# Window attention on one core: values written to DRAM twice in a skewed layout, a new block order in xn, and a branch hint on TensorE's loop

## The chip, the cores and the metric

The kernel runs on one core of a Trainium2 chip. The metric is the device time of one execution in microseconds; lower is better. The core has TensorE (PE, matrix multiply; PEld is its weight load), VectorE (DVE), ScalarE (ACT), GpSimd (POOL) and SyncE (SP, which here only issues DMAs), which run their own instruction streams and meet at semaphores.

## What is computed

The input x is 32 images of 256 channels by 56 x 56 pixels, in fp32. Each image is group-normalised (32 groups of 8 channels), and windowed attention is applied twice to the result:

```python
qk = einsum('bchw,oc->bohw', gn(x), qk_w)          # 512 outputs: q and k of 4 heads x 64
v  = relu(einsum('bchw,oc->bohw', gn(x), v_w))     # 256 outputs
part_c: windows of 7 x 7 neighbouring pixels        # "close", 64 windows of 49 tokens
part_r: pixels 8 apart in both directions form one window   # "dilated", again 64 of 49
attn = softmax(q k^T / 8);  o = attn v              # for each window and head
out = x + o_remote + o_close
```

A dilated window (i, j) holds the pixels (8a + i, 8b + j) for a, b in 0..6. So the same q, k and v are used twice, in two groupings of the pixels into windows.

## The kernel before

**Units and steps.** An image is two units, one for each half of the channels (two heads each). A unit is 8 steps of attention: 4 for the close windows, then 4 for the dilated ones; each step handles two rows of 8 windows for two heads. So an image is 16 steps (e = 0..15), and all engines walk through them. In a step TensorE computes the scores of attention step e (L474, 64 small matmuls), the q projection of one row of windows (L416 to L418), the product with the values for attention step e - 2 (`mix`, L506, 64 small matmuls), the k projection, the transposition of the probabilities of step e - 1 (`turn`, L486) and the v projection. The projections run ahead of the attention: `projected(e)` says that step e projects row (e - 3) mod 8 of the next unit, so the last row (7) of a unit is projected in its step 2 (and 10).

**Softmax.** DVE takes the maximum, subtracts it, sums and inverts (L671, L678, L684, L689), ACT exponentiates (L595), POOL multiplies (L790). DVE also turns the v projection out of PSUM through the relu into `vc` (L641), takes the statistics of the image after next (L647, `stats`) and adds the outcome to the residual `res` (L699, `add`). ACT writes the normalised x in fp16 to `xn_hi` (`x_part`, L584), POOL the rest of it to `xn_lo` (`low`, L784).

**How the values reach the dilated grouping.** q and k are regrouped by POOL inside SBUF (`relay`, L811). v has its tokens on partitions, so its regrouping goes through DRAM, all of it on SP's queue. `scatter` writes each row of windows of `vc` to `v_close` (2 DMAs, L317). When a unit's last row has landed, `move` copies `v_close` to `v_dil` inside DRAM, pixel by pixel of 512 B, with 14 DMAs (L335). When these have landed, `gather` reads the 8 rows of dilated windows to `vd` with 16 DMAs (L347). `mix` of the dilated steps waits for its row's gather (`s_in`).

**SP's order.** SP issues everything in the order in which `step` is written, and waits in that order too:

```python
if e % HALF == 3 and at.attends(e):
    move(at, e // HALF)
if e % HALF == 4 and at.attends(e):
    reached(s_move, ...)             # all 14 moves landed
    for j in range(HALF // 2):
        gather(at, e + j)
```

Step e of SP holds `scatter(e - 1)`, which waits for DVE's copy of the v projection of step e - 1. So what SP does in its step e comes at the earliest when TensorE begins step e. The other DMAs on the queue are the loads of x (`xin`, one chunk of 196 KB at a time, L305), the store of `res` (L357) and the next load of it (L352), 1568 KB each.

**The loop.** TensorE's program is written out for the first image; images 1 to 30 are a `Fori` loop of 30 rounds whose body is one image (all 16 steps, L541), and the last image is written out again. The other engines have their own loops of the same kind.

Of the kernel before, what the change touches and what calls it, by code (L numbers as in the profile page):

```python
# [37 lines left out]
F32 = mybir.dt.float32  # L38
F16 = mybir.dt.float16
ALU = mybir.AluOpType  # L40
# [24 lines left out]
MOVES = 14  # L65
DILATED = WS * (SIDE - 1) + NW * (WS - 1) + 1
# [9 lines left out]
def window_attention(nc, x, qk_wt, v_wt, eye, grp, out):  # L76
# [4 lines left out]
    v_close = nc.dram_tensor("v_close", (2, PIX * P), F32).ap()  # L81
    v_dil = nc.dram_tensor("v_dil", (2, NW * DILATED * P), F32).ap()

    ctx = ExitStack()
    with ctx:
# [72 lines left out]
        s_move = sem("s_move")  # L158
# [104 lines left out]
        def slotted(a, offset):  # L263
            return view(a, offset, [[SLOT, NW], [1, TOK]])
# [7 lines left out]
        def mixed(bank, dil):  # L272

            if dil:
                return view(bank, 0, [[SIDE // 2, 2 * WS], [1, SIDE // 2]])
            return view(bank, 0, [[WS, SIDE], [1, WS]])

        def residual(hp, dil, row, odd):
# [4 lines left out]
            return view(a, SIDE * WS * row + WS * odd, [[2 * WS, SIDE], [1, WS]])  # L283
# [10 lines left out]
        def _(sp):  # L294
# [13 lines left out]
            def scatter(at, e):  # L308
# [10 lines left out]
            def move(at, unit):  # L319

                for s in s_out:
                    reached(s, at.unit(unit, 64, 64))
                for s in s_in:
                    reached(s, at.unit(unit - 2, 32, 32))
                for w in range(NW):
                    for carry, lo, hi in ((0, 0, WS - w), (1, WS - w, WS)):
                        if lo == hi:
                            continue
                        a = v_close[unit % 2:unit % 2 + 1, :]
                        b = v_dil[unit % 2:unit % 2 + 1, :]  # L330
                        i = bass.AP(a.tensor, a.offset + P * ((GROUP + 1) * lo + w + (GROUP - WS) * carry),
                                    [[P * WS, SIDE], [P * (GROUP + 1), hi - lo], [1, P]])
                        o = bass.AP(b.tensor, b.offset + P * (DILATED * w + NW * lo),
                                    [[P * WS, SIDE], [P * NW, hi - lo], [1, P]])
                        sp.dma_start(o, i).then_inc(s_move, 16)  # L335

            def gather(at, e):

                unit, dil, rows = attended(e)
                for rr in range(2):  # L340
                    slot = rows[rr]
                    for odd in range(2):
                        b = v_dil[unit:unit + 1, :]
                        i = bass.AP(b.tensor, b.offset + P * (odd * DILATED + WS * rows[rr]),
                                    [[P * NW, TOK], [2 * DILATED * P, NW // 2], [1, P]])
# [13 lines left out]
            def step(at, e, source):  # L359
# [504 lines left out]
```

## Time and profile before

| | |
|---|---|
| median of 3 runs | 4092.21 us (4060.77 to 4093.78) |
| the profiled execution | 4117.03 us |
| its span, first to last instruction | 4115.2 us |
| mean granted clock of TensorE | 0.921 of full |
| TensorE busy (matmuls) | 3593.6 us, 87% |
| VectorE busy | 2783.5 us, 68% |
| ScalarE busy | 2039.0 us, 50% |
| GpSimd busy | 2075.4 us, 50% |
| share of the 16 DMA engines used by SP's queue | 47.8% |

A share is taken over the whole span. The span covers 32 images, so about 127 us each once the loop runs. The granted clock is the speed that TensorE was allowed: 1.00 is 2.4 GHz, 0.50 is 1.2 GHz.

### The profile page before, as it was taken

The page shows a single profiled execution, that of the slowest core. Times are in us where ns is not written, and L with a number is a line of the kernel's source. Part 1 is how long each engine was busy: PE and PEld are TensorE (multiplying, and loading weights), DVE is VectorE, ACT ScalarE, POOL GpSimd, SP SyncE. Part 2 cuts the span into 40 slices and gives each one's busy share as a digit, 9 for nine tenths or more (in the row PEclk, how much of TensorE's full clock was granted, in tenths as well). Part 3 has the DMA queues.
Part 4 walks back from the last instruction along what each step waited for, and adds up shares of the span by engine and source line. Part 5 has one row for each costly group of instructions (what it writes and reads, how often), then busy time and mean ns, then how long its engine had stood idle before and what let it go on. Part 6 is the DMA issues. An engine that isn't in the chain of part 4 may idle for free.

```text
span 4115.2 us, 209833 instructions
## 1 busy us (share of the span) xinstructions
PE 3593.6 (87%) x88192; PEld 2849.4 (69%) x88192; DVE 2783.5 (68%) x4344; ACT 2039.0 (50%) x3585; POOL 2075.4 (50%) x2887
## 2 busy tenths in 40 slices
PE   5989888898888988888988889888899888898887
PEld 4767667677676766767766767667677676776776
DVE  5767666676676766767766667666677666676666
ACT  4555444554445554455544455444555445554453
POOL 3545545455454554555544545545455455554553
PEclk9999989898899999999999999989999998998998
DMA  4554444544445454455454554544545445544454
GB/s 132 163 166 150 156 138 156 169 147 157 140 158 164 153 162 153 141 159 171 151 158 140 165 166 146 155 145 154 169 150 165 149 144 160 161 157 154 137 172 130
DMA packets 725066, 634.44 MB, mean 154 GB/s; under 512 B 37424, under 2 KB 707504, under 8 KB 707760
## 3 DMA queue, kind: packets, MB, share of 16 engines
q1 hardware_dynamic: 723312, 619.72, 47.8%
q8 instruction: 762, 12.48, 1.3%
q14 instruction: 160, 1.31, 0.1%
q10 hardware_dynamic: 832, 0.92, 0.1%
HBM read 414.97 MB, written 308.28 MB: 176 GB/s over the span
## 4 chain that ended last, share of the span: by engine, by line
PE 42%; SPq 20%; DMA 17%; issue 11%; DVE 5%; POOL 3%; ACT 2%; POOLq 0%; DVEq 0%; ACTq 0%
SPq L335 17%; PE ps_j L416 8%; PE ps_o L506 8%; PE ps_j L417 7%; PE ps_j L418 7%; PE ps_t L486 6%; DMA vd<-v_dil 6%; DMA v_dil<-v_close 6%; PE ps_s L474 5%; DMA v_close<-vc 5%; POOL qd L811 2%; SPq L347 1%; DVE res L699 1%; DVE sums L684 1%; POOL pr L790 1%
## 5 line engine op out<-in xcount | busy, mean ns | idle before, releaser
L790 POOL TENSOR_TENSOR pr<-ex,rsum 128x784 f32<-128x784 f32 x512 | 770.3, 1504 | 1791.6 <-DVE rsum L689 1709.6
L551 ACT ACTIVATE qc<-ps_j 128x392 f32<-128x392 f32 x1024 | 521.9, 510 | 923.5 <-PE ps_j L418 912.8
L699 DVE SCALAR_TENSOR_TENSOR res<-ps_o,inv_w,res 128x392 f32<-128x392 f32 x1024 | 593.2, 621 | 449.8 <-PE ps_o L506 437.6
L551 ACT ACTIVATE pt<-ps_t 128x392 f32<-128x392 f32 x1024 | 506.9, 495 | 780.1 <-PE ps_t L486 780.1
L811 POOL COPY qd<-qc 128x392 f32<-128x392 f32 (+6 forms) x1792 | 830.8, 589 | 0.0
L416 PE MATMUL ps_j<-xn_hi,w_hi 128*128 128x392 f16 x2048 | 730.0, 356 | 19.8 <-POOL xn_lo L784 18.4
L641 DVE TENSOR_SCALAR vc<-ps_j 128x512 f32<-128x512 f32 x512 | 353.8, 691 | 581.0 <-PE ps_j L418 577.6
L416 PE MATMUL ps_j<-w_hi,xn_hi 128*128 128x128 f16 x4096 | 730.7, 222 | 6.7 <-ACT qc L551 6.7
L417 PE MATMUL ps_j<-w_lo,xn_hi 128*128 128x128 f16 x4096 | 729.3, 222 | 0.0
L418 PE MATMUL ps_j<-w_hi,xn_lo 128*128 128x128 f16 x4096 | 727.9, 222 | 0.0
L417 PE MATMUL ps_j<-xn_lo,w_hi 128*128 128x392 f16 x2048 | 720.2, 352 | 0.0
L418 PE MATMUL ps_j<-xn_hi,w_lo 128*128 128x392 f16 x2048 | 719.1, 351 | 0.0
L595 ACT ACTIVATE ex<-ex,exp_scale 128x784 f32<-128x784 f32 x512 | 485.9, 949 | 329.9 <-DVE ex L678 329.4
L671 DVE TENSOR_REDUCE smax<-ps_s 128x16 f32<-128x784 f32 x512 | 492.1, 961 | 207.6 <-PE ps_s L474 206.6
L506 PE MATMUL ps_o<-pt,vd 49*64 49x49 f32 x16384 | 375.0, 244 | 256.4 <-DMA vd<-v_dil 233.0
L506 PEld LDWEIGHTS ps_o<-pt,vd 49*64 49x64 f32 x16384 | 331.4, 157 | 362.6 <-issue 361.6
L486 PE MATMUL ps_t<-unit_matrix,pr 128*128 128x128 f32 x4096 | 568.6, 285 | 2.3 <-POOL pr L790 2.3
L784 POOL TENSOR_TENSOR xn_lo<-xt,xn_hi 128x392 f16<-128x392 f32 x512 | 465.2, 909 | 204.7 <-ACT xn_hi L584 202.7
L486 PEld LDWEIGHTS ps_t<-unit_matrix,pr 128*128 128x128 f32 x4096 | 516.2, 149 | 67.8 <-issue 12.2
L678 DVE TENSOR_TENSOR ex<-ps_s,smax 128x784 f32<-128x784 f32 x512 | 498.9, 974 | 23.0
L684 DVE TENSOR_REDUCE sums<-ex 128x16 f32<-128x784 f32 x512 | 491.6, 960 | 2.0 <-ACT ex L595 2.0
L474 PE MATMUL ps_s<-qc 64*49 64x49 f32 x16384 | 281.8, 216 | 194.2 <-issue 193.4
(47 smaller groups left out, 4418.3 us busy)
## 6 DMA issues: line engine op xcount, KB each, us to landing
xin<-x_dram SPq DMA_DIRECT2D x527, 196.0 KB, 4.4
res<-x_dram SPq DMA_DIRECT2D x64, 1568.0 KB, 8.1
v_close<-vc SPq DMA_DIRECT2D x1024, 98.0 KB
vd<-v_dil SPq DMA_DIRECT2D x1024, 98.0 KB
out_dram<-res SPq DMA_DIRECT2D x64, 1568.0 KB, 6.9
v_dil<-v_close SPq DMA_DIRECT2D x128, 196.0 KB
v_dil<-v_close SPq DMA_DIRECT2D x128, 168.0 KB
v_dil<-v_close SPq DMA_DIRECT2D x128, 140.0 KB
```

Of the source, the lines that this page charges most:

```text
L335: sp.dma_start(o, i).then_inc(s_move, 16)
L416: mm(o, stat[0], mov[0], start=first, stop=False)
L417: mm(o, stat[0], mov[1], start=False, stop=False)
L418: return mm(o, stat[1], mov[0], start=False, stop=last)
L486: f = nc.tensor.transpose(ps_t[:, rr, o:o + P], pr[:, e % 2, n:n + 2, :], unit_matrix[:])
L506: f = mm(in_rows(ps_o[ch, odd, :], dil, rr, 2 * wh + jj), values[keys, 2 * wh + jj, ch], pt[keys, rr, t:t + TOK], start=True, stop=True)
L551: return nc.scalar.activation(o, i, ACT.Copy)
L678: V.tensor_tensor(ex[:, e % E_BUFFERS, :].rearrange("p (h w t) -> p h w t", h=2, t=TOK), score_bank(), smax[:, e % 2, :].rearrange("p (h w ...
L684: V.tensor_reduce(sums[:, e % 2, :], by_window(ex[:, e % E_BUFFERS, :]), axis=AX, op=ALU.add).then_inc(s_sum, 1)
L699: f = V.scalar_tensor_tensor(acc, mixed(ps_o[:, odd, :], dil), v_scale, acc, ALU.mult, ALU.add)
L790: G.tensor_tensor(out=view(pr[:, e % 2, :, :], 0, [[SLOT, 2 * NW], [1, TOK]]), in0=by_window(ex[:, e % E_BUFFERS, :]), in1=rsum[:, e % 2, ...
L811: f = G.tensor_copy(out=o, in_=i)
```

## The change

- **Values.** `v_close` and `v_dil` are gone, and `move` with them. `scatter` writes each row of windows twice to one tensor `v_wide`, 4 DMAs for a row in place of 2: two for the two halves of the partitions, each of them a second time at a place that is shifted (`again`). With the skew (17 blocks of 128 floats for a step of one pixel group) the pixels of one dilated window lie at one constant step, so that `gather` can read them with the three-dimensional pattern that it had. A window's four neighbours lie side by side, so a write's contiguous run is 512 floats (2 KB), or 384 in one of the four DMAs, where it was 128 floats (512 B).
- **SP's order.** `gather` is issued in step 3 (and 11) of SP, right behind the last scatter, and no longer in step 4 (12) behind the moves. The store and the load of `res` are issued two steps later each.
- **Block order in xn.** The 8 windows of a row stand in `xn_hi` and `xn_lo` as 0, 4, 1, 5, ... in place of 0, 1, 2, ..., so that partitions 0 to 48 of `vc` get windows 0 to 3 and partitions 64 to 112 windows 4 to 7. `x_part` on ACT, `low` on POOL, `tokens` on TensorE and the residual's add on DVE address accordingly. The count of elements is the same everywhere.
- **Branch hint.** TensorE's loop is made by `nc.Fori(..., hint_back_edge=True)`: a hint instruction at the top of each round names the branch at the round's end.

```diff
-MOVES = 14
-DILATED = WS * (SIDE - 1) + NW * (WS - 1) + 1
+SKEW = 17
+Y_STEP = WS * SKEW
+B_STEP = NW * SKEW - 1
+WIDE = Y_STEP * (SIDE - 1) + B_STEP * (2 * WS - 1) + NW
...
+            w = w if dil else NW // 2 * (w % 2) + w // 2
...
-                reached(s_out[r % 4], at.unit(unit, 64, 32 * (r // 4)))
-                for odd in range(2):
-                    a = view(v_close[unit % 2:unit % 2 + 1, :], odd * GROUP * P + r * TOK * P, [])
-                    o = bass.AP(a.tensor, a.offset, [[P, TOK], [2 * GROUP * P, NW // 2], [1, P]])
-                    i = vc[SLOT * odd:SLOT * odd + TOK, r, :, :]
-                    sp.dma_start(o, i).then_inc(s_out[r % 4], 16)
+                reached(s_out[r % 4], at.unit(unit, 128, 64 * (r // 4)))
+                if r == 0:
+                    for s in s_in:
+                        reached(s, at.unit(unit - 2, 32, 32))
+                for side in range(2):
+                    for again in range(2):
+                        lo = 1 if again and not side else 0
+                        n = P * (NW // 2 - lo)
+                        a = v_wide[unit % 2:unit % 2 + 1, :]
+                        at_f = Y_STEP * WS * r + NW // 2 * side + lo + again * (WS * B_STEP - 1)
+                        o = bass.AP(a.tensor, a.offset + P * at_f, [[P * Y_STEP, WS], [P * B_STEP, WS], [1, n]])
+                        i = vc[SLOT * side:SLOT * side + TOK, r, lo:, :]
+                        sp.dma_start(o, i).then_inc(s_out[r % 4], 16)
...
-                    i = bass.AP(b.tensor, b.offset + P * (odd * DILATED + WS * rows[rr]),
-                                [[P * NW, TOK], [2 * DILATED * P, NW // 2], [1, P]])
+                    i = bass.AP(a.tensor, a.offset + P * (Y_STEP * rows[rr] + B_STEP * odd),
+                                [[P * (B_STEP + 1), TOK], [2 * B_STEP * P, NW // 2], [1, P]])
...
                 if e % HALF == 3 and at.attends(e):
-                    move(at, e // HALF)
-                if e % HALF == 4 and at.attends(e):
-                    reached(s_move, at.unit(e // HALF, 16 * MOVES, 16 * MOVES))
-                    reached(s_mix, at.row(e - 5, 1))
+                    reached(s_mix, at.row(e - 4, 1))
                     for j in range(HALF // 2):
-                        gather(at, e + j)
-                if e == 2 and at.attends(-1):
+                        gather(at, e + 1 + j)
+                if e == 4 and at.attends(-1):
                     residual_out(at, -1, at.it - 1, 1)
-                if e == 4 and at.attends(-1):
+                if e == 6 and at.attends(-1):
                     residual_in(at, 0, at.it, 1)
-                if e == 10:
+                if e == 12:
                     residual_out(at, 7, at.it, 0)
-                if e == 12 and at.projects(STEPS - 1):
+                if e == 14 and at.projects(STEPS - 1):
                     residual_in(at, 1, at.it + 1, 0)
...
-            with pe.Fori(1, images - 1) as it:
+            with nc.Fori(1, images - 1, engines=(mybir.EngineType.PE,), hint_back_edge=True) as it:
...
-                nc.scalar.activation(view(xn_hi[:, t, :], r * XROW, [[SLOT, NW], [WS, WS], [1, WS]]), blocks(t, r), ACT.Identity,
-                                     bias=norm[:, 1, t:t + 1], scale=norm[:, 0, t:t + 1]).then_inc(s_xhi, 1)
+                i = view(xin[:, t, :], GROUP * r, [[SIDE // 2, 2], [WS, NW // 2], [SIDE, WS], [1, WS]])
+                o = view(xn_hi[:, t, :], r * XROW, [[SLOT, 2], [2 * SLOT, NW // 2], [WS, WS], [1, WS]])
+                nc.scalar.activation(o, i, ACT.Identity, bias=norm[:, 1, t:t + 1], scale=norm[:, 0, t:t + 1]).then_inc(s_xhi, 1)
```

SP's rows in the loop from the scatter of a unit's row 6 on (steps 2 to 4), before. `v_close` is the plain copy of v, `v_dil` the regrouped one:

```order
L317 DMA v_close<-vc 49x4x128 [waits s_vout,s_out2]
L317 DMA v_close<-vc 49x4x128
L357 ISA [waits s_add]
L357 DMA out_dram<-res 128x3136
L204 REGISTER_ALU
L317 DMA v_close<-vc 49x4x128 [waits s_vout,s_out3]
...
L335 DMA v_dil<-v_close 56x7x128 [waits s_in0,s_in1,s_in2,s_in3,s_in4,s_in5,s_in6,s_in7]
...
L317 DMA v_close<-vc 49x4x128 [waits s_vout,s_out0]
...
L204 REGISTER_ALU [waits s_move]
L347 DMA vd<-v_dil 49x4x128 [waits s_mix]
L347 DMA vd<-v_dil 49x4x128 x15
L352 ISA [waits s_store1]
```

The same place after:

```order
L327 DMA v_wide<-vc 7x7x512 [waits s_vout,s_out3]
L327 DMA v_wide<-vc 7x7x384
L327 DMA v_wide<-vc 7x7x512 x2
L204 REGISTER_ALU
L204 REGISTER_ALU [waits s_mix]
L341 DMA vd<-v_wide 49x4x128 [waits s_out0,s_out1,s_out2,s_out3]
L341 DMA vd<-v_wide 49x4x128 x3
...
L204 REGISTER_ALU
L327 DMA v_wide<-vc 7x7x512 [waits s_vout,s_out0,s_in0,s_in1,s_in2,s_in3,s_in4,s_in5,s_in6,s_in7]
L327 DMA v_wide<-vc 7x7x384
L327 DMA v_wide<-vc 7x7x512 x2
L351 ISA [waits s_add]
```

The 14 rows of `v_dil` are gone, the gathers stand ahead of the next unit's first scatter, and the store of `res` stands behind them where it stood before the last scatter.

SP's rows a little further in the loop (steps 4 and 5), before. `xin` is a chunk of the image after next, `res` the next load of the residual:

```order
L352 DMA res<-x_dram 128x3136
L204 REGISTER_ALU
L204 REGISTER_ALU [waits s_xhi]
L305 ISA [waits s_load0]
L305 DMA xin<-x_dram 128x392
L204 REGISTER_ALU
L305 ISA [waits s_xhi,s_load1]
L305 DMA xin<-x_dram 128x392
```

The same place after, from the store in step 4 to the load in step 6:

```order
L351 DMA out_dram<-res 128x3136
L204 REGISTER_ALU
L204 REGISTER_ALU [waits s_xhi]
L308 ISA [waits s_load0]
L308 DMA xin<-x_dram 128x392
...
L327 DMA v_wide<-vc 7x7x512 [waits s_vout,s_out2]
L327 DMA v_wide<-vc 7x7x384
L327 DMA v_wide<-vc 7x7x512 x2
L346 ISA [waits s_store1]
L346 DMA res<-x_dram 128x3136
```

Ahead of the first chunk stands now the store of `res`, and its load comes behind the second pair of chunks.

## Rows read from the trace of the kernel before

**Rows 1.** The page, part 1: busy time of each engine.

```profile
span 4115.2 us, 209833 instructions
...
PE 3593.6 (87%) x88192; PEld 2849.4 (69%) x88192; DVE 2783.5 (68%) x4344; ACT 2039.0 (50%) x3585; POOL 2075.4 (50%) x2887
```

**Rows 2.** The page, part 4: the chain that ended last, by engine.

```profile
PE 42%; SPq 20%; DMA 17%; issue 11%; DVE 5%; POOL 3%; ACT 2%; POOLq 0%; DVEq 0%; ACTq 0%
```

**Rows 3.** Waits of the whole span: who waited for whom, total us, times, longest.

```profile
PE ps_o L506 <- DMA vd<-v_dil: 233.0, 120, 11.0
...
PE ps_s L474 <- issue: 193.4, 87, 5.4
...
PE ps_o L506 <- issue: 35.3, 50, 4.0
```

**Rows 4.** TensorE's timeline over a loop edge: start, us, instruction, idle before it.

```profile
1074.13 1.58 PE L474 MATMUL ps_s<-qc 64*49 64x49 f32 x62 [4.25 <-issue]
1077.03 0.32 PE L474 MATMUL ps_s<-qc 64*49 64x49 f32 x2 [1.32 <-issue]
...
1079.35 1.96 PE L506 MATMUL ps_o<-pt,vd 49*64 49x49 f32 x64
...
1085.45 0.98 PE L474 MATMUL ps_s<-qc 64*49 64x49 f32 x64
...
1087.49 1.15 PE L506 MATMUL ps_o<-pt,vd 49*64 49x49 f32 x64
```

**Rows 5.** Windows, TensorE's steps 1, 6, 14, 15, 0, then 4, 8, 9.

```profile
sum 187.36, PE 187.36 PEld 150.92 DVE 179.61 ACT 75.92 POOL 147.75; mean PE 6.46 PEld 5.20 DVE 6.19 ACT 2.62 POOL 5.09
...
347.48:360.09 12.61, 9.61 (x175) 7.55 (x173) 4.93 (x7) 6.34 (x12) 4.19 (x5) 0.73 0.57 160
...
sum 329.83, PE 250.65 PEld 194.05 DVE 142.89 ACT 165.82 POOL 116.81; mean PE 8.64 PEld 6.69 DVE 4.93 ACT 5.72 POOL 4.03
...
sum 401.26, PE 269.12 PEld 209.03 DVE 153.73 ACT 129.10 POOL 93.56; mean PE 9.28 PEld 7.21 DVE 5.30 ACT 4.45 POOL 3.23
...
sum 305.91, PE 188.73 PEld 151.08 DVE 212.58 ACT 128.40 POOL 159.79; mean PE 6.51 PEld 5.21 DVE 7.33 ACT 4.43 POOL 5.51
...
430.34:441.17 10.83, 8.65 (x172) 6.36 (x173) 4.24 (x6) 2.62 (x5) 1.09 (x2) 0.68 0.29 82
...
sum 321.53, PE 273.87 PEld 200.26 DVE 122.85 ACT 76.06 POOL 56.86; mean PE 9.44 PEld 6.91 DVE 4.24 ACT 2.62 POOL 1.96
...
sum 635.50, PE 584.76 PEld 465.29 DVE 453.54 ACT 359.10 POOL 459.89; mean PE 6.72 PEld 5.35 DVE 5.21 ACT 4.13 POOL 5.29
```

A window runs from the first score matmul of a step to that of the next, in images 2 to 30 of 0 to 31: 29 windows for one step, 87 for the last row. A row of one window gives its length, the busy time of PE, PEld, DVE, ACT and POOL, the granted clock, the busy share of the 16 DMA engines and GB/s. The two rows of one window are of step 6 and of step 0.

**Rows 6.** SP's timeline, steps 3 to 6 of one image: start, us until the last issue.

```profile
1099.38 2.00 SPq L317 DMA_DIRECT2D v_close<-vc  x2
1103.85 11.45 SPq L335 DMA_DIRECT2D v_dil<-v_close  x14
1115.58 0.76 SPq L317 DMA_DIRECT2D v_close<-vc  x2
1118.42 9.41 SPq L347 DMA_DIRECT2D vd<-v_dil  x16
```

**Rows 7.** TensorE's timeline in step 6 of the same image.

```profile
1123.81 0.95 PE L506 MATMUL ps_o<-pt,vd 49*64 49x49 f32 x32 [1.32 <-DMA vd<-v_dil]
```

**Rows 8.** The page, part 2: DMA packets of the whole span by size.

```profile
DMA packets 725066, 634.44 MB, mean 154 GB/s; under 512 B 37424, under 2 KB 707504, under 8 KB 707760
```

**Rows 9.** Windows: gathers alone, then the load of res with two chunks of x.

```profile
1246.00:1250.00 4.00, 2.09 (x59) 1.32 (x55) 1.95 (x2) 2.69 (x5) 1.82 (x2) 1.00 0.44 127
1256.50:1260.50 4.00, 4.00 (x87) 2.98 (x86) 3.74 (x5) 2.62 (x6) 1.41 (x2) 1.00 1.00 353
```

**Rows 10.** VectorE's timeline at the begin of a step 8.

```profile
1263.56 0.57 DVE L647 BATCH_NORM_STATS2 bn<-xin 128x6 f32<-128x392 f32 x1 [0.98 <-DMA xin<-x_dram]
```

**Rows 11.** Groups by line: busy us, mean ns of one, idle before.

```profile
L699 DVE SCALAR_TENSOR_TENSOR res<-ps_o,inv_w,res 128x392 f32<-128x392 f32 x1024 | 593.2, 621 | 449.8 <-PE ps_o L506 437.6
...
L784 POOL TENSOR_TENSOR xn_lo<-xt,xn_hi 128x392 f16<-128x392 f32 x512 | 465.2, 909 | 204.7 <-ACT xn_hi L584 202.7
```

More of the change, by code:

```diff
@@ L263, in slotted, with by_half @@
         def slotted(a, offset):
-            return view(a, offset, [[SLOT, NW], [1, TOK]])
+            return view(a, offset, [[SLOT, 2], [2 * SLOT, NW // 2], [1, TOK]])
+        def by_half(a):
+            return view(a, 0, [[GROUP // 2, 2], [TOK, NW // 2], [1, TOK]])
         def in_rows(bank, dil, rr, wp):
@@ L282, in residual @@
                 return view(a, SIDE * row + odd, [[SIDE * NW // 2, 2 * WS], [2, SIDE // 2]])
-            return view(a, SIDE * WS * row + WS * odd, [[2 * WS, SIDE], [1, WS]])
+            return view(a, SIDE * WS * row + SIDE // 2 * odd, [[SIDE, 2 * WS], [1, SIDE // 2]])
         def unwritten(a):
@@ L311, in scatter @@
                 reached(s_vout, at.proj(e))
-                reached(s_out[r % 4], at.unit(unit, 64, 32 * (r // 4)))
-                for odd in range(2):
-                    a = view(v_close[unit % 2:unit % 2 + 1, :], odd * GROUP * P + r * TOK * P, [])
-                    o = bass.AP(a.tensor, a.offset, [[P, TOK], [2 * GROUP * P, NW // 2], [1, P]])
-                    i = vc[SLOT * odd:SLOT * odd + TOK, r, :, :]
-                    sp.dma_start(o, i).then_inc(s_out[r % 4], 16)
[L319 to L335, printed above, removed]
@@ L337, in gather @@
             def gather(at, e):
                 unit, dil, rows = attended(e)
+                for s in s_out:
+                    reached(s, at.unit(unit, 128, 128))
                 for rr in range(2):
@@ L342, in gather @@
                     for odd in range(2):
-                        b = v_dil[unit:unit + 1, :]
-                        i = bass.AP(b.tensor, b.offset + P * (odd * DILATED + WS * rows[rr]),
-                                    [[P * NW, TOK], [2 * DILATED * P, NW // 2], [1, P]])
+                        a = v_wide[unit:unit + 1, :]
+                        i = bass.AP(a.tensor, a.offset + P * (Y_STEP * rows[rr] + B_STEP * odd),
+                                    [[P * (B_STEP + 1), TOK], [2 * B_STEP * P, NW // 2], [1, P]])
                         o = vd[SLOT * odd:SLOT * odd + TOK, slot, :, :]
@@ L638, in v_part @@
                 need(dve, s_mix, at.row(HALF * before + r // 2, r % 2))
-                need(dve, s_out[r % 4], at.unit(before, 64, 32 * (r // 4) + 32))
+                need(dve, s_out[r % 4], at.unit(before, 128, 64 * (r // 4) + 64))
                 dve.wait_ge(s_v, at.proj(e))
@@ L698, in add @@
                     acc = residual(hp, dil, rows[0], odd)
-                    f = V.scalar_tensor_tensor(acc, mixed(ps_o[:, odd, :], dil), v_scale, acc, ALU.mult, ALU.add)
+                    f = V.scalar_tensor_tensor(acc, mixed(ps_o[:, odd, :]), v_scale, acc, ALU.mult, ALU.add)
                 f.then_inc(s_add, 1)
@@ L783, in low @@
                 pool.wait_ge(s_xhi, at.chunk(1, k))
-                G.tensor_tensor(out=slotted(xn_lo[:, t, :], r * XROW), in0=by_window(xt[:, k % XT_BUFFERS, :]),
+                G.tensor_tensor(out=slotted(xn_lo[:, t, :], r * XROW), in0=by_half(xt[:, k % XT_BUFFERS, :]),
                                 in1=slotted(xn_hi[:, t, :], r * XROW), op=ALU.subtract).then_inc(s_xlo, 1)
```

10 lines of the change are left out of this document (3 added, 7 removed).

## The prediction

> **What bounds the kernel now.** I read the busy times first. TensorE is busy for 87% of the span, the next engine for 68% [rows 1]. The chain that ended last spends 42% of the span on PE, but 20% on SP's queue, 17% on DMAs and 11% on "issue", time in which PE waits for nothing that the profile shows [rows 2]. So TensorE is the bound, with holes in it. The waits name the holes: 233.0 us before `mix` for the gather of v, and 193.4 us and 35.3 us of "issue" before scores and `mix` [rows 3]. These make only 462 us; a third part shows in the timeline. After a hole the same 64 matmuls of `mix` take 1.96 us where they otherwise take 1.15 us [rows 4]: the granted clock has fallen to its lower level, 1.2 GHz. With a mean clock of 0.921 that costs (1 - 0.921) x 4115 = 325 us over the span.
>
> The table by step puts it in places [rows 5]. An undisturbed step takes 187.36 / 29 = 6.46 us, with PE busy all of it. Sixteen of them make 103.4 us, while an image takes 127. The excess, a mean over 29 images:
> - steps 6 and 14, where `mix` waits for the gather: 329.83 + 401.26 - 2 x 187.36 = 356.4, **12.29 us an image**, clock included (one window shows 0.73).
> - the end of step 15 and step 0, the loop's edge: 28 of the 29 windows of step 15 hold an edge (the last ends the loop), (305.91 - 187.36) / 28 = 4.23; step 0 gives (321.53 - 187.36) / 29 = 4.63. Together **8.86 us an edge**, 29 edges.
> - steps 4, 8 and 9: 635.50 - 3 x 187.36 = 73.4, **2.53 us an image**, at full clock.
>
> The rest is about 0.4 us in step 3 for the statistics' matmuls.
>
> **The wait for the gather.** SP's timeline shows its cause [rows 6]. In step 3 SP issues the last scatter from 1099.4 on, the scatter lands, the 14 moves are issued one by one over 11.45 us, land in their turn, and the first gather goes out at 1118.42; step 4's scatter, which SP must pass too, costs little. `mix` stands waiting in step 6, and its second half, due at 1122.5, starts at 1123.81 after 1.32 us of hole [rows 7]. After the change the gather goes out when the last scatter has landed, which is when the moves began: 1103.85. It is 14.6 us earlier. The unit's last scatter is four DMAs now; the two took 2.0 us to issue, so I add 1 to 2 us for issue and as much for landing. The first gather, which took 1123.8 - 1118.4 = 5.4 us until the last of what `mix` needed had landed, is then complete at about 1104 + 3 + 5.4 = 1112.6, with that half of `mix` due at 1122.5: some 10 us to spare. Later rows have another step each. The wait goes, and the clock stretch that it causes goes with it: 12.29 x 31 = **381 us** (the first image has less of it).
>
> **Does the queue behind it hold?** The 16 gathers took 9.41 us to issue [rows 6]. Behind them now wait the next unit's first scatter, the store of `res`, two chunks of x and the load of `res`. None is needed soon: the scatter for the next gather 8 steps later, the load of `res` by the add of step 10 (or 2), some four steps after it can start. The nearest is the first chunk of x, which `stats` needs in step 8, ahead of that step's maximum. DVE waited 0.98 us for it before [rows 10], off PE's path, with a load of `res` just ahead of it; now a store of the same size is ahead, and both go out some 8 us earlier. So zero, with a rival for it below.
>
> **Bytes on the engines.** While gathers run alone, the 16 DMA engines are 0.44 busy at 127 GB/s; loads with 128 rows fill all 16, 1.00 at 353 GB/s [rows 9]. 0.44 x 16 is seven engines: a DMA with 49 rows runs on seven. The new scatter (7 x 7 x 512) will do so too, I take it. In a unit the gathers move 1.606 MB: 12.6 us. The scatters move 8 x (3 x 100,352 + 75,264 B) = 3.01 MB, at between 127 GB/s and 353 x 7/16 = 154 GB/s, so 19.5 to 23.7 us, where they took 12.6. x and `res` move 4.8 MB at 353 GB/s: 13.6 us. The seven engines carry 46 to 50 us in a unit, before it was 12.6 + 12.6 + 6.3 (moves, on twice as many engines if these have 56 rows over 14) + 13.6 = 45. The unit shrinks from half an image of 127.2 us, 63.6, to about 55 us. That is 83 to 91% against 71%: the load is not saved, only moved, but each part has slack. I take zero and keep the price of overload for a rival.
>
> The Trainium skill, page "DMA: Bandwidth & Descriptors", section "Why a DMA increments its semaphore by 16 and not by 1", says that the engine count is the largest number up to 16 that divides the outermost sizes of both sides. By it 49 rows give 7, 56 rows give 14, and the new outer size 7 gives 7. The trace agrees for 49 with its 0.44; no row shows a DMA with outer size 7 against 49.
>
> **The branch hint.** At the loop's edge PE idles 4.25 us, runs 62 matmuls, idles 1.32 us more, and goes on at the low clock until the next step [rows 4]. The trace has no hinted edge, so I bound it. At best all of 8.86 x 29 = 257 us goes. At worst nothing (the hint costs an instruction a round). I read the two holes as two pieces of the program that arrive one after the other: the second came only 1.32 + 1.58 = 2.9 us after the first began to run. A hint that brings the first piece early need not bring the second. So I take away 4.23 us of step 15 whole, and leave in step 0 the second hole and one short low-clock stretch, 1.5 + 1.9 = 3.4 us of the 4.63. Gain 8.86 - 3.4 = 5.46, x 29 = **158 us**, nearer to the upper bound since the first hole is the direct object of the hint.
>
> The Trainium skill, page "Runtime: NRT & Kernel Launch", section "Instruction fetch mechanics", says that code comes in blocks of 256 instructions, the next one while the current runs, and that a taken branch out of that window waits for its target's block. The trace agrees on the wait (4.25 us). The page knows no remedy; by it alone the term of 158 us would be 0.
>
> **The other holes.** The 2.53 us in steps 4, 8 and 9 are "issue" at the same place in every image, so instruction fetch in my reading. In steps 8 and 9 SP was catching up with x and scatters after its jam; now the jam is smaller, but gathers run in steps 4 and 12. Bounds: all gone (-78 us), doubled (+78). I take no change.
>
> **Block order in xn.** The counts stay. `low` costs 909 ns and `add` 621 ns [rows 11]; both have patterns with one dimension more, or longer runs, and POOL and DVE have room: in step 1 DVE is busy 6.19 of 6.46 us [rows 5], the fullest step, so 0.1 us more on each of its instructions would show there (about +0.3 us a step in three steps, +30 us). Less than nothing is possible too, with runs of 28 for runs of 7, but off the path. TensorE's reads of `xn` have one dimension more; I take 0.
>
> **Sum.** On the profiled execution: 4117 - 381 - 158 = 3578. It lies 25 us above the median, so **3553**; I forecast 3550.
>
> **Rivals.**
> 1. The hint removes the whole edge: both holes and the low clock. For: the second hole may only follow from the first. Against: its separate 1.32 us. 3550 - 99 = 3451.
> 2. The hint does nothing. For: no edge in the trace was ever cheap. 3550 + 158 = 3708. If the gather's wait also stayed, the change would not do what it says; 14.6 us of lead against a wait of some 3 makes that very unlikely.
> 3. The wait for v turns into another: the first chunks of x, queued behind gathers, scatter and store, hold up `stats` in step 8, and with it the maximum and the next scores. If late by 5 us, some 3 us of hole and a short low-clock stretch of 1.7 us: 4.7 x 31 = 146. 3696. For: DVE waited there already [rows 10]. Against: the issue is earlier.
> 4. Slower than before: the seven engines saturate. Writes of 2 KB far apart in DRAM are in no row. If they ran at half the gathers' rate, 64 GB/s, scatters took 47 us and a unit 47 + 12.6 + 13.6 = 73 us, an image 147 in place of 127: 4092 + 20 x 32 = 4730. It decides against the change from 3.01 MB / (63.6 - 26.2) us = 80 GB/s downward. Against: large packets moved faster than small ones [rows 9].
>
> **Chances.** The forecast, 3490 to 3610: 50%. Rival 1: 18%. Rival 2: 9%. Rival 3: 14%. Rival 4 or a like overload: 3%. The last 6%: fetch holes all gone together with rival 1 (3373), or grown. The range must hold 8 in 10: the forecast, rival 1 and rival 3, so 3430 to 3700. A measurement of this kernel tells about 1% (its three runs differ by 0.8%). Faster by over 1%: 0.96; within 1%: 0.01; slower: 0.03.
>
> **What would show it.** No wait of `mix` for `vd` beyond a few us in total; steps 6 and 14 at 6.4 us at clock 1.00; the first gather issued about 6 us into step 3; 725,066 packets [rows 8] down to some 418,000 (200,704 of the moves gone, the scatters' halved, and their counters); mean clock about 0.97. Step 15 near 6.5 us and step 0 near 9.9 us for my reading of the hint, 6.5 for rival 1, both over 10 for rival 2. A wait of DVE for `xin` over 3 us in step 8 would mean rival 3, scatters landing after 5 us and more rival 4. I would be wrong altogether if undisturbed steps were longer than 6.46 us, since every term stands on that floor.

## The result

The changed kernel takes 3764.55 us (3752.29 to 3775.89) against 4079.52 us before on the same chip: ratio 0.923, 95% interval 0.917 to 0.929. Measured again later it was 3765.82 us, ratio 0.918 (0.915 to 0.922). It is clearly faster, as forecast, but 215 us short of the forecast of 3550 and above the range of 3430 to 3700.

The changed kernel's page, parts 1, 2 and 4, against [rows 1, 2, 8]:

```profile
span 3761.9 us, 210637 instructions
...
PE 3465.2 (92%) x88192; PEld 2757.7 (73%) x88192; DVE 2783.0 (74%) x4344; ACT 2038.8 (54%) x3585; POOL 2074.0 (55%) x2887
...
DMA packets 418468, 619.97 MB, mean 165 GB/s; under 512 B 32049, under 2 KB 325809, under 8 KB 401329
...
PE 91%; issue 7%; DVE 1%; ACT 0%; DMA 0%; POOL 0%; POOLq 0%; SPq 0%; DVEq 0%; ACTq 0%
```

SP's queue and the DMAs have left the chain (20% and 17% before, 0% now); "issue" has stayed, 7% after 11%. The waits of the changed kernel, against [rows 3]:

```profile
PE ps_s L465 <- issue: 138.2, 67, 6.8
PE ps_o L497 <- issue: 86.3, 84, 3.7
PE ps_j L409 <- issue: 10.4, 7, 2.7
```

There is no row of PE waiting for `vd` any more (233.0 us before). The issue waits before `mix` rose from 35.3 to 86.3 us. The table by step says where. The same windows as in [rows 5] (29 images; the sums of steps 1, 6, 14, 15, 0, 9, and of 4, 8 and 9 together):

```profile
sum 205.11, PE 193.48 PEld 153.52 DVE 179.94 ACT 76.86 POOL 163.76; mean PE 6.67 PEld 5.29 DVE 6.20 ACT 2.65 POOL 5.65
...
sum 186.35, PE 186.35 PEld 149.90 DVE 142.87 ACT 151.70 POOL 96.31; mean PE 6.43 PEld 5.17 DVE 4.93 ACT 5.23 POOL 3.32
...
sum 186.33, PE 186.33 PEld 149.94 DVE 153.76 ACT 116.02 POOL 69.97; mean PE 6.43 PEld 5.17 DVE 5.30 ACT 4.00 POOL 2.41
...
sum 257.70, PE 213.67 PEld 169.11 DVE 161.33 ACT 129.41 POOL 86.58; mean PE 7.37 PEld 5.83 DVE 5.56 ACT 4.46 POOL 2.99
...
sum 355.77, PE 247.31 PEld 183.55 DVE 176.15 ACT 89.65 POOL 155.69; mean PE 8.53 PEld 6.33 DVE 6.07 ACT 3.09 POOL 5.37
...
sum 262.69, PE 216.18 PEld 168.94 DVE 156.07 ACT 119.07 POOL 221.50; mean PE 7.45 PEld 5.83 DVE 5.38 ACT 4.11 POOL 7.64
...
sum 653.58, PE 598.90 PEld 474.89 DVE 453.19 ACT 362.12 POOL 467.73; mean PE 6.88 PEld 5.46 DVE 5.21 ACT 4.16 POOL 5.38
```

Divide each sum by 29. Steps 6 and 14 are undisturbed, 6.43 us each. Step 15 fell from 10.55 to 8.89 us, step 0 rose from 11.09 to 12.27, so the two steps at the loop's edge took 21.64 us together then and take 21.15 us now. Step 9 is the dearest of the middle at 9.06 us.

TensorE's timeline over a loop edge of the changed kernel, against [rows 4]:

```profile
2367.43 0.99 PE L465 MATMUL ps_s<-qc 64*49 64x49 f32 x62
...
2372.69 0.40 PE L465 MATMUL ps_s<-qc 64*49 64x49 f32 x2 [4.28 <-issue]
...
2375.10 1.57 PE L497 MATMUL ps_o<-pt,vd 49*64 49x49 f32 x64
```

The 62 matmuls at the head start without a hole; it was 4.25 us. But the hole behind them, 1.32 us before, is 4.28 us, and the low clock follows it as it did. The first hole has gone, and the second has grown by 3.0 us.

SP's timeline of the changed kernel around that edge, and in an image where TensorE's second hole was short:

```profile
2360.74 3.16 SPq L327 DMA_DIRECT2D v_wide<-vc  x4
2364.18 0.35 SPq L346 DMA_DIRECT2D res<-x_dram  x1
...
1219.86 0.35 SPq L346 DMA_DIRECT2D res<-x_dram  x1
```

The load of `res` (1568 KB) went out 3.3 us ahead of the loop's head at 2367.43, and the hole is 4.28 us. In the other image the head came at 1218.07, the load after it, and the hole is half:

```profile
1221.18 0.30 PE L465 MATMUL ps_s<-qc 64*49 64x49 f32 x2 [2.14 <-issue]
```

That gave the theory. **Theory A:** "issue" is TensorE waiting for its own code, which comes by DMA; it comes late when the 1568 KB transfers of `res` are under way, and the change moved these to where the code is needed. **Theory B:** the hint itself disturbs the order in which code blocks come, and moves a hole rather than removing it.

Counting TensorE's instructions in the trace from the loop's head puts the holes of the changed kernel at 124, 3196, 3453 and 5500: the first, and then 12, 13 and 21 times 256 further on (within one). Before, they were at 126, 1661, 2941 and 3453, and at the branch. In images 2 to 30 of both kernels every hole named "issue" of over 0.3 us (113 before, 127 in the changed kernel) stands at the loop's head or within ten instructions of such a place (some records are missing from a trace). So the code comes in blocks of 256 instructions, and the loop's first block holds just 124 to 126 of the loop's instructions, 0.99 us of work at the full clock.

### The profile page after: what moved, and what is told of

It reads as the page before. It is cut to its first block, busy times and chain, and to the rows that moved or that the text cites. A ratio compares the mean times of both kernels' runs of the same rounds, so it can differ in the third digit from the quotient of the medians.

```text
span 3761.9 us, 210637 instructions
## 1 busy us (share of the span) xinstructions
PE 3465.2 (92%) x88192; PEld 2757.7 (73%) x88192; DVE 2783.0 (74%) x4344; ACT 2038.8 (54%) x3585; POOL 2074.0 (55%) x2887
## 2 busy tenths in 40 slices
DMA packets 418468, 619.97 MB, mean 165 GB/s; under 512 B 32049, under 2 KB 325809, under 8 KB 401329
## 4 chain that ended last, share of the span: by engine, by line
PE 91%; issue 7%; DVE 1%; ACT 0%; DMA 0%; POOL 0%; POOLq 0%; SPq 0%; DVEq 0%; ACTq 0%
PE ps_j L407 19%; PE ps_o L497 16%; PE ps_j L409 16%; PE ps_j L408 16%; PE ps_s L465 13%; PE ps_t L477 12%; DMA xin<-x_dram 0%; PE ps_s L444 0%; ACT xt L568 0%; POOL pr L782 0%; ACT xn_hi L577 0%; DVE bn L639 0%; PE ps_s L448 0%; DVE ext L732 0%; DVE ex L670 0%
## 5 line engine op out<-in xcount | busy, mean ns | idle before, releaser
L407 PE MATMUL ps_j<-xn_hi,w_hi 128*128 128x392 f16 x2048 | 710.1, 347 | 18.6 <-POOL xn_lo L776 17.5
L407 PE MATMUL ps_j<-w_hi,xn_hi 128*128 128x128 f16 x4096 | 719.4, 220 | 7.1 <-ACT qc L542 7.1
L408 PE MATMUL ps_j<-w_lo,xn_hi 128*128 128x128 f16 x4096 | 718.9, 220 | 0.0
L409 PE MATMUL ps_j<-xn_hi,w_lo 128*128 128x392 f16 x2048 | 698.9, 341 | 10.4 <-issue 10.4
L408 PE MATMUL ps_j<-xn_lo,w_hi 128*128 128x392 f16 x2048 | 698.9, 341 | 0.0
L477 PE MATMUL ps_t<-unit_matrix,pr 128*128 128x128 f32 x4096 | 543.8, 277 | 5.5 <-POOL pr L782 5.4
L477 PEld LDWEIGHTS ps_t<-unit_matrix,pr 128*128 128x128 f32 x4096 | 491.0, 143 | 64.1 <-POOL pr L782 6.4
L497 PEld LDWEIGHTS ps_o<-pt,vd 49*64 49x64 f32 x16384 | 301.6, 144 | 178.1 <-issue 177.4
L497 PE MATMUL ps_o<-pt,vd 49*64 49x49 f32 x16384 | 343.0, 230 | 79.1 <-issue 78.1
L407 PEld LDWEIGHTS ps_j<-w_hi,xn_hi 128*128 128x128 f16 x4096 | 406.3, 99 | 7.9 <-ACT qc L542 7.5
```

The source lines that it names most:

```text
L407: mm(o, stat[0], mov[0], start=first, stop=False)
L408: mm(o, stat[0], mov[1], start=False, stop=False)
L409: return mm(o, stat[1], mov[0], start=False, stop=last)
L477: f = nc.tensor.transpose(ps_t[:, rr, o:o + P], pr[:, e % 2, n:n + 2, :], unit_matrix[:])
L497: f = mm(in_rows(ps_o[ch, odd, :], dil, rr, 2 * wh + jj), values[keys, 2 * wh + jj, ch], pt[keys, rr, t:t + TOK], start=True, stop=True)
```

## The experiments

Of each kernel the table gives the device time, the ratio to before with its interval where there is one, and TensorE's steps 15 and 0 (mean of 29 images; 6.46 undisturbed). The kernel before was run beside each group: its medians were 4103.61 us beside the runs a to d, 4088.68 beside e, g and h, 4100.87 beside i, 4098.56 beside j. Beside e, g and h three of its seven executions took 4026 to 4069 us and four 4089 to 4091; the ratios of that group are taken to the three, which makes them larger and wider than the others.

| kernel | us | ratio | step 15 | step 0 |
|---|---|---|---|---|
| before | 4079.52 | | 10.55 | 11.09 |
| changed | 3764.55 | 0.923 (0.917 to 0.929) | 8.89 | 12.27 |
| b_hintonly | 4041.06 | 0.987 (0.980 to 0.993) | 8.02 | 11.15 |
| a_nohint | 3927.58 | none | 13.89 | 11.74 |
| c_resback | 3698.36 | 0.904 (0.897 to 0.910) | 8.40 | 10.46 |
| d_ressplit | 3864.82 | 0.942 (0.936 to 0.948) | 6.88 | 10.57 |
| h_smallres | 3518.45 | 0.871 (0.863 to 0.879) | 6.75 | 9.79 |
| e_head96 | 3711.32 | 0.917 (0.908 to 0.927) | 9.21 | 11.13 |
| g_back_head96 | 3598.34 | 0.891 (0.882 to 0.900) | 8.45 | 7.54 |
| g_back_head64 | 3625.23 | 0.897 (0.888 to 0.906) | 10.89 | 7.07 |
| i_spread96 | 3633.26 | 0.886 (0.884 to 0.887) | 7.21 | 7.81 |
| i_nohint96 | 3649.47 | 0.891 (0.887 to 0.896) | 10.88 | 8.19 |
| j_after (changed) | 3765.82 | 0.918 (0.915 to 0.922) | 8.78 | 12.53 |
| j_best (as g_back_head96) | 3608.05 | 0.880 (0.878 to 0.883) | 8.84 | 7.55 |

**The hint taken out of the changed kernel.**

```diff
-            with nc.Fori(1, images - 1, engines=(mybir.EngineType.PE,), hint_back_edge=True) as it:
+            with pe.Fori(1, images - 1) as it:
```

> The changed kernel without its branch hint, all else as changed. After the change the wait for the gathers is gone (steps 6 and 14 at 6.42 us), but holes named issue stand in step 0 (mean 12.27 us), step 9 (9.06) and step 15 (8.89). Theory A (traffic): these holes are late code blocks, held up by the store and the load of res, whose packets of 12.5 KB use the same DMA engines; the hint has taken away only the hole of 4.2 us at the branch. Then without the hint the hole in the middle of step 15 stays, one of 4 us at the branch comes back, and the time is 3765 + 29 x 4.2 = 3885. Theory B (order of fetches): the hint itself brings the hole in the middle of step 15 and lengthens the one in step 0, since the hinted block is fetched in the place of the next one. Then without it steps 15 and 0 are as before the change (10.6 and 11.1 us), against 8.9 and 12.3 with it: 3780.

3927.58 us median, but its four executions were 3937.98, 3743.8, 3940.85 and 3917.18, so no ratio is given and the hint's price can't be read from it. Its profiled execution (3937.98 us) does tell where the holes stand. TensorE's timeline there, end of a step 15 and the next step 0:

```profile
2605.24 0.91 PE L497 MATMUL ps_o<-pt,vd 49*64 49x49 f32 x38 [2.08 <-issue]
...
2614.86 1.58 PE L465 MATMUL ps_s<-qc 64*49 64x49 f32 x62 [5.37 <-issue]
...
2618.22 0.32 PE L465 MATMUL ps_s<-qc 64*49 64x49 f32 x2 [1.78 <-issue]
```

The hole in the middle of step 15 (first row) stands there without the hint too, so the hint doesn't make it: against theory B in that point. The hole at the branch is back, 4.6 us in the mean of 29 edges where the changed kernel has 0.3. Another point looks like theory B: the second hole, in step 0, is 2.4 us in the mean here and 3.7 with the hint. But the load of `res` is further on at the loop's head here: it lands 2.1 us after the head in the mean, and in the changed kernel, where it went out ahead of the head (20 edges of 29), 6.3 us after it. So theory A allows for this too. Steps 15 and 0 together are 25.6 us in this execution, 4.5 more than in the changed kernel. It is one of the three long ones, though, and the short one, 3743.8 us, lies below the changed kernel itself. Why it was 5% shorter was not found, so the price of the hint in this layout stays open.

**The hint alone, on the kernel before.**

```diff
-            with pe.Fori(1, images - 1) as it:
+            with nc.Fori(1, images - 1, engines=(mybir.EngineType.PE,), hint_back_edge=True) as it:
```

> The kernel before with the hint alone (4080 without). Theory A: the hole at the branch goes (4.2 us of step 15), the second in step 0 stays near 1.5 us, no hole in the middle of step 15: 4080 - 29 x 4.2 = 3958, or 3910 if the shorter hole also spares one low-clock stretch. Theory B: the hole moves into the middle of step 15 and into step 0, nothing or little is gained: 4060 to 4080.

4041.06, between the two forecasts: theory A's 3958 is missed, B's 4060 too. Against the 4103.61 us beside it that is 63 us saved, where A had 122 and B 20 at most. Step 15 gave back 2.5 us of its 4.1, step 0 nothing. So the hint makes the head come sooner, but still 1.6 us late in the mean of 29 edges (0.4 to 2.9), and the second block's hole doesn't shrink: it goes from 1.6 to 2.2 us. The hint is worth 2.5 us an edge here, about 1%, with an interval of 0.980 to 0.993.

**The transfers of res back to SP's steps 2, 4, 10 and 12.**

```diff
-                if e == 4 and at.attends(-1):
+                if e == 2 and at.attends(-1):
                     residual_out(at, -1, at.it - 1, 1)
-                if e == 6 and at.attends(-1):
+                if e == 4 and at.attends(-1):
                     residual_in(at, 0, at.it, 1)
-                if e == 12:
+                if e == 10:
                     residual_out(at, 7, at.it, 0)
-                if e == 14 and at.projects(STEPS - 1):
+                if e == 12 and at.projects(STEPS - 1):
                     residual_in(at, 1, at.it + 1, 0)
```

> The changed kernel with the store and the load of res issued in SP's steps 2, 4, 10 and 12 as before the change, in place of 4, 6, 12 and 14. Theory A: the load no longer runs over the loop's edge, the hole in step 0 shrinks from about 4.5 us to 2 with less low clock, and the one in step 15 goes or moves a step ahead: about 5 us an image, 3765 - 150 = 3615. Theory B: no difference, 3765, within 30.

3698.36: theory A's sign, half its size. Step 9 went from 9.06 to 6.66 and step 0 from 12.27 to 10.46, but steps 7, 11 and 12 took 2.7 us of it back (7.50, 7.73 and 7.16, from 6.78, 6.47 and 6.42), since the same transfers now pass other block starts. This part of the change cost 66 us.

**Smaller packets for res.**

```diff
-                sp.dma_start(res[:, t, :], x_d[source, t]).then_inc(s_res[t], 16)
+                for g in range(NW):
+                    c = slice(GROUP * g, GROUP * (g + 1))
+                    sp.dma_start(res[:, t, c], x_d[source, t, :, c]).then_inc(s_res[t], 16)
```

(the store likewise, and the waits for 128 in place of 16)

> The changed kernel with each store and load of res cut into 8 DMAs of 392 columns, so that its packets have 1568 B in place of 12,544 B; same places, same bytes. Theory A, if the size of the packets is what holds up a code block: step 9 and step 15 near 6.5 us, step 0 near 9 us: 3765 - (2.6 + 2.4 + 3.3) x 30 = 3515. Theory A, if the amount of traffic is what counts: no difference. Theory B: step 9 alone, 3765 - 78 = 3690.

3864.82, slower than the changed kernel, and yet the holes in question went: step 9 is 7.12 us and step 15 6.88. The loss has another cause, and it is rival 3 of the prediction. VectorE's waits in this kernel:

```profile
DVE bn L643 <- DMA xin<-x_dram: 260.9, 72, 8.7
PE ps_s L469 <- ACT qc L546: 245.4, 30, 11.4
```

(14.1 us in the changed kernel for the first row; the second, TensorE's, has no counterpart there.) The 28 more issues of an image make SP's queue late, the chunks of x come late, and DVE waits for them. At the end of step 2 TensorE waits 8.4 us in each image for ACT's `qc`: step 2 is 15.07 us. I read the two waits, about equal in sum, as one chain; what lies between them is not shown. Part of the relief in steps 9 and 15 may come from the queue's shift too, so this run alone does not separate size from amount.

**Most of the traffic of res left out.** Its loads and stores in the loop move 392 of 3136 columns; the rest of the output is not written.

```diff
-                sp.dma_start(res[:, t, :], x_d[source, t]).then_inc(s_res[t], 16)
+                n = PIX if isinstance(source, int) and source == 0 else GROUP
+                sp.dma_start(res[:, t, 0:n], x_d[source, t, :, 0:n]).then_inc(s_res[t], 16)
...
-                sp.dma_start(out_d[target, t], res[:, t, :]).then_inc(s_store[t], 16)
+                sp.dma_start(out_d[target, t, :, 0:GROUP], res[:, t, 0:GROUP]).then_inc(s_store[t], 16)
```

> The changed kernel, but the stores and loads of res in the loop move one eighth of it (392 of 3136 columns); the rest of the output is left out, so this is no version of the kernel, only a measurement of what that traffic costs. Theory A (code blocks are late because of the traffic of res): steps 9 and 15 fall to near 6.5 us, step 0 to about 8.5, since there a hole of some 2 us stays that comes from the loop's first piece of only 126 instructions: 3765 - 31 x (2.6 + 2.4 + 3.7) = 3495. Theory B (the hint's order of fetches): step 9 alone, 3690.

3518.45 against theory A's 3495 and theory B's 3690. Windows of steps 9, 15 and 0 of this kernel (29 each):

```profile
sum 194.63, PE 192.58 PEld 154.10 DVE 153.80 ACT 116.18 POOL 194.63; mean PE 6.64 PEld 5.31 DVE 5.30 ACT 4.01 POOL 6.71
...
sum 195.68, PE 188.41 PEld 150.83 DVE 160.35 ACT 124.68 POOL 78.54; mean PE 6.50 PEld 5.20 DVE 5.53 ACT 4.30 POOL 2.71
...
sum 283.97, PE 223.09 PEld 171.97 DVE 176.64 ACT 95.18 POOL 160.08; mean PE 7.69 PEld 5.93 DVE 6.09 ACT 3.28 POOL 5.52
```

That is 6.71, 6.75 and 9.79 us: with the hint in place, the holes in steps 9 and 15 all but vanish with that traffic. This is theory A's forecast and excludes theory B's. What stays is step 0, with a hole of 2.1 us.

**The code's own packets.** The traces hold the packets that fetch code, on a queue of their own, so theory A can be seen at work. The queue of TensorE's code, in the kernel before and in the changed one:

```profile
q8 instruction: 762, 12.48, 1.3%
...
q8 instruction: 734, 12.03, 1.3%
```

A packet has 16.4 KB. I take q8 for TensorE's, since 22 blocks of 256 instructions an image make some 700 packets, and since TensorE goes on 1.4 us after one has landed (median of the 127 holes of the changed kernel; 1.5 us of the 113 before). Now the two loop edges shown above. The DMA view of the changed kernel for the first 0.93 us behind the head, first where the load of `res` was issued after the head (1218.07), then where it had gone out 3.3 us ahead of it (2367.43):

```profile
q1 hardware_dynamic: 70, 0.12, 36.7%
q8 instruction: 1, 0.02, 9.6%
...
q1 hardware_dynamic: 27, 0.34, 95.0%
```

In the first the packet starts 0.3 us behind the head and the hole is 2.14 us. In the second the 16 engines are 95% busy with data, the packet starts only at 2370.30, 2.9 us behind the head, lands at 2371.23, and TensorE goes on at 2372.69: the hole of 4.28 us. So it is in all 29 images. Where the load went out ahead of the head (20 of them), the packet starts 3.1 us behind it, the hole is 4.5 us and step 0 takes 13.4 us, in the mean; in the other 9 it is 0.6, 2.1 and 9.7 us. With the traffic of `res` cut to an eighth (h_smallres) the packet starts 0.6 us behind the head. So the growth of this hole is the late packet, and the packet is late behind the load of `res`. It shows also why a hole stays with no such load about: 0.3 us until the packet starts, 0.9 us for it and 1.4 us behind it are 2.6 us, against 0.99 us of work, which leaves the 1.6 us of the kernel before.

**The loop's head at another slot of its code block.**

```diff
-            with nc.Fori(1, images - 1, engines=(mybir.EngineType.PE,), hint_back_edge=True) as it:
+            with nc.Fori(1, images - 1, engines=(mybir.EngineType.PE,), hint_back_edge=True,
+                         head_slot={mybir.EngineType.PE: 96}) as it:
```

> The changed kernel with the head of TensorE's loop loaded at slot 96 of a code block of 256 instructions; it stood at slot 130 or so (the holes came 124 instructions into the loop and every 256 from there). The loop's first piece is then 160 instructions in place of 126, and its last 125 in place of 158. Theory A with the fetch started at the branch: the hole in step 0 is shorter by the time of 34 more instructions, about 1.1 us, and some rounds lose the low clock: 3765 - 29 x 1.5 = 3720. If the hinted block comes late for want of time in the last piece, a hole at the branch grows by 0.8 us instead, and the time is 3765 within 30.

3711.32, near the 3720 of theory A, but not all from where it was forecast: step 0 gave 1.1 us (11.13), and step 9 another 1.4 (7.69, from 9.06), since the block starts of the middle moved too. The holes moved to 158, 2462 and 2718 instructions, which confirms the count of 256. The ratio, 0.917 (0.908 to 0.927), doesn't separate this kernel from the changed one (0.918 and 0.923); the times do (3699 to 3724 us against 3735 to 3779, in all executions), if the chips, which are not the same, are alike.

Both edits together, at slot 96:

> The store and load of res back in their places of before the change (3698), and the loop's head at slot 96. Theory A: in this layout the hole in step 0 is 1.7 us, of which 1.1 go, and with it most of the low clock there: step 0 from 10.5 to 8 us, 3698 - 29 x 2.5 = 3625. Theory B: 3698.

3598.34, better than the 3625 that was expected. Its windows of steps 15 and 0:

```profile
sum 245.14, PE 198.54 PEld 158.28 DVE 173.43 ACT 133.13 POOL 96.95; mean PE 6.85 PEld 5.46 DVE 5.98 ACT 4.59 POOL 3.34
...
sum 218.55, PE 201.65 PEld 159.23 DVE 161.19 ACT 86.98 POOL 131.62; mean PE 6.95 PEld 5.49 DVE 5.56 ACT 3.00 POOL 4.54
```

Step 0 is 7.54 us, 5 us below the changed kernel. The two edits save 166 us together and 66 and 53 alone, so they help each other: a short hole also spares the low clock. From c_resback to this kernel the hole in step 0 shrank by 1.6 us (2.15 to 0.52), the step by 2.9, and its mean granted clock rose from 0.83 to 0.97.

And at slot 64:

> As the one before, with the head at slot 64: first piece 192 instructions, last piece 93. The first hole goes wholly by theory A (step 0 near 6.9), but the last piece leaves only 2.6 us for the hinted block, so a hole of about 0.5 us at the branch: 3698 - 29 x 3 = 3610. If the hinted block is only asked for in the last piece and takes 4 us, the hole at the branch is 1.5 us and the time as at slot 96 or above it.

3625.23 against 3610. Step 0 is 7.07, near the 6.9 expected, and step 15 is 10.89. The forecast hole at the branch is small (over 0.3 us in 8 of 29 images); the holes stand at the last block's start, 5566 instructions in, in all 29 images, 2.4 us in the mean. So the two ends of the loop trade against each other. Why the last block comes that late at this slot was not shown.

**Finer pieces of res, spread over the steps, at slot 96.** In `step`:

```diff
...
+                if e in (2, 4) and at.attends(-1):
+                    residual_out(at, -1, at.it - 1, 1, (e - 2, e - 1))
+                if e in (6, 7) and at.attends(-1):
+                    residual_in(at, 0, at.it, 1, (2 * e - 12, 2 * e - 11))
...
```

> Head at slot 96, and each store and load of res as four DMAs of 784 columns (packets of 3136 B), two of them in a step: stores in SP's steps 2 and 4 (10 and 12), loads in 6 and 7 (14 and 15). Same bytes as all others. Theory A: with the whole transfers the steps 7, 12 and 15 keep 1.2, 1.4 and 2.0 us of late code (whole image 110.1 us against 103.8 undisturbed). If it is the burst that holds a code block up, half of these 4.6 us goes: 3598 - 31 x 2.3 = 3527. If it is the amount, nothing: 3598. If SP's queue falls behind for the 12 more issues a unit, as with 8 pieces, a load of res comes late and step 2 or 10 grows: over 3650.

3633.26, neither 3527 nor 3598. Steps 7 and 15 did fall (6.44 and 7.21 us), but steps 1, 2 and 10 rose to 7.57, 8.15 and 7.66. The waits name what holds up step 2:

```profile
DVE bn L644 <- DMA xin<-x_dram: 62.7, 36, 8.8
PE ps_s L469 <- ACT qc L547: 41.3, 27, 7.1
```

The same two waits as in d_ressplit, smaller: SP's queue runs late again. It is the third of the outcomes named, in a mild form. In steps 1 and 10 the holes are named "issue" (0.7 us in each of 29 images, 1.1 us in 18 of them): there the pieces of `res` pass block starts that were free before.

**The hint's price in the best layout** (g_back_head96 without it):

> The kernel g_back_head96 (3598) without the hint, head slot and places of res the same. It prices the hint where the second hole is gone. Theory A (the hint takes away the hole at the branch and nothing else, and the low clock that follows it): step 15 grows by 4.2 us and step 0 by up to 3.5 us of low clock: 3598 + 29 x (4.2 to 7.7) = 3720 to 3820. Theory B (the hint only moves the hole): 3598 within 30.

3649.47, so the hint is worth 51 us against the 3598 of g_back_head96, not the 120 to 220 expected; against the tighter repetition below (ratio 0.880, 0.878 to 0.883) it is 41 us, and the intervals don't overlap. Step 15 grew by 2.4 us, not 4.2, and step 0 by 0.7. Both theories missed the size: the hint removes a hole, as A has it, but without it the hole at the branch is 3.0 us in the mean (2.6 to 3.5), not 4.2, and with it 0.8 us of hole stays.

**The changed kernel and the best one on one chip.**

> The changed kernel itself once more, on the same chip as the next one, so that the two can be compared directly: 3765, ratio 0.92 to before.

> The changed kernel with the transfers of res back in their places and the loop's head at slot 96, again. By theory A it keeps its gain of 4 to 5% over the changed kernel on the same chip: 3600, ratio 0.88 to before. By theory B both are equal.

3765.82 us, ratio 0.918 (0.915 to 0.922), and 3608.05 us, ratio 0.880 (0.878 to 0.883). The version with the transfers in their old places and the head at slot 96 beats the changed kernel by 4.2%. Its page:

```profile
span 3605.2 us, 210638 instructions
...
PE 3394.8 (94%) x88192; PEld 2715.7 (75%) x88192; DVE 2781.1 (77%) x4344; ACT 2040.8 (57%) x3585; POOL 2073.0 (58%) x2887
```

## Why the prediction was wrong

**The wait for the gather: right.** 12.29 us an image were forecast from steps 6 and 14; measured (329.83 + 401.26 - 186.35 - 186.33) / 29 = 12.36. The lead over the need held. SP's timeline of the changed kernel, against [rows 6]:

```profile
2399.65 9.11 SPq L341 DMA_DIRECT2D vd<-v_wide  x16
```

Step 3 began at 2392.9 there, so the gathers go out 6.8 us into it ("about 6").

**The branch hint: the step that failed.** The prediction took "5.46 x 29 = 158 us" for it, "nearer to the upper bound since the first hole is the direct object of the hint". Measured in the changed kernel, steps 15 and 0 together went from 21.64 to 21.15 us: 0.5 us an edge, 5.0 short. With the transfers of `res` in their old places (c_resback) they are 18.86 us, a gain of 2.8 us. So 2.7 of the 5.0 us are the hint's own term, mis-sized, and 2.3 are the shift of `res` below. The hint's term had two parts. "I take away 4.23 us of step 15 whole": the hint alone took 2.5 us (b_hintonly), since the hinted head still came 1.6 us late. And 1.2 of the 4.63 us of step 0, as one low-clock stretch spared: the hint alone took nothing there, since the second hole stayed (1.6 us, with it 2.2).

**"So zero, with a rival for it below": the other failed step.** The shift of the transfers of `res` by two steps was weighed against their own deadlines and against the chunks of x only. It was not weighed against TensorE's code, though the prediction itself read "issue" as instruction fetch. The shift put the load of `res` at the loop's edge, where the first block holds 124 instructions, and the block's packet then starts 3.1 us behind the head in place of 0.6. Undoing the shift gave 1.8 us in step 0, 2.4 us in step 9 and 0.5 us in step 15, and 66 us in all after what other steps took back.

**The other holes.** "I take no change", bounds -78 to +78 us: steps 4, 8 and 9 went from 635.50 to 653.58 us, +0.6 us an image. That is near the forecast by chance: step 9 rose by 1.8 us (7.23 to 9.06) and step 8 fell by 1.0 (7.52 to 6.54), as the transfers moved. Steps 1 and 7 took another 1 us. The edge's 5.0 us at 29 edges and these 1.6 us in 31 images are 144 + 50 = 194 us. From profiled to profiled execution the miss is 3764 - 3578 = 186 us. The rest to 215 us is the 25 us that the prediction took off for a profiled execution above its median, which the changed kernel's is not (3763.67 against 3764.55), and the rounding to 3550.

**Rivals.** Rival 1 (whole edge gone) is excluded, rival 2 (no gain from the hint) is nearly what the edge shows in this kernel, though by another mechanism: the hint works and its gain is given back. Rival 3 did not come in the changed kernel (14.1 us of waits for x), but a kernel with more issues on SP fell into it. Rival 4 did not come: the engines carried the scatters, and TensorE has no wait for `vd`. The price of the scatter's issue held: its four DMAs take 3.2 us, 0.75 us each, where the two took 2.0 us in [rows 6] and 1 to 2 us were added. (The sum behind it, 1104 + 3 + 5.4, is 1112.4 and not 1112.6; nothing hangs on that.) The instructions of its line in the changed kernel (xcount: duration ns min/median/max, first and last start):

```profile
L327 SPq DMA_DIRECT2D v_wide<-vc x2048: 737/746/2812, 53.6 to 3732.3; - x187
```

The old one had a median of 351 ns. **Block order in xn** cost nothing: `low` is still 909 ns, `add` 621 ns, and an undisturbed step is 6.47 us. **Packets** came out at 418,468, some 418,000 forecast. **The floor** of 6.46 us held.

Open: why one execution without the hint was 5% shorter than the others, why slot 64 delays the last block, and how far the size of packets matters beside their amount.

## What to carry to other kernels

When a large transfer is moved in a queue, list what else uses the same engines at its new place, the compute engine's own code among it, and not only the transfer's deadline. A wait named "issue" at a fixed instruction of a loop is a resource with a place: count the instructions to it, and check what the change puts there. And when two holes follow one another, price the removal of the first by what the second will then be, not by its present length.

## What the runs showed of the hardware

- TensorE's holes named "issue" stand at the loop's head and every 256 instructions, at a phase that follows the loop's head slot: 124 to 126 in the first layout, 158 at slot 96, 190 at slot 64 (5566 less 21 times 256).
- A block of code comes as one packet of 16.4 KB on a DMA queue of its own. TensorE went on 1.4 us after its landing (median of 127 holes). With 95% of the 16 engines' time taken by other transfers the packet started 2.9 us behind the loop's head, without the load of `res` ahead of it 0.3 us.
- At a taken back edge the head was 4.2 us late in the mean without a hint (kernel before), 1.6 us with it in the same kernel, where the load of `res` lands 0.6 to 3.2 us ahead of the head, and 0.3 us in the changed kernel. The next block came 1.6 us late in the kernel before (1.2 to 2.3) and 4.5 us late (3.2 to 6.8) where that load had gone out ahead of the head.
- With the hint the queue of TensorE's code moved 28 packets less (734 after 762), about one for each of the 29 back edges.
- The Trainium skill, page "Runtime: NRT & Kernel Launch", section "Instruction fetch mechanics", calls the cost of passing into a new block "mostly hidden". Here it was hidden in undisturbed stretches only: the holes named issue sum to some 235 us of 3762 in the changed kernel.
- Issuing a DMA with a DRAM side of 7 x 7 x 512 took 0.75 us on SP, though it has a quarter of the packets of one of 49 x 4 x 128, which took 0.35 us.
